# A hypergraph convolution kernel: the 0/1 incidence matrix is turned by a transposing DMA instead of by four matmuls

## The chip, the core and the metric

The kernel runs on one core of a Trainium2 chip. The metric is the device time of one execution in microseconds (us), of which several were taken. Engine names as in the profile: PE is the tensor engine, DVE the vector engine, ACT the scalar engine, POOL the GpSimd engine, and SP the engine that here only issues DMAs.

## The reference

The sizes here are N = 32 samples, each with 256 nodes, 256 hyperedges and 256 features; the hidden width is 512. All data are fp32. The layer is used twice, with a layer norm between, and a residual and a second norm behind:

```
def hypergraph_conv(x, adj, W, b):
    H = (adj != 0).astype(x.dtype)             # [N,256,256], 0 or 1
    w = adj.reshape(N, -1)[:, :C]              # first row of adj
    xw = einsum('ncd,hd->nch', x, W)
    Dn = einsum('nce,ne->nc', H, w);  Dn = where(Dn > 0, 1/Dn, 0)
    Be = H.sum(axis=1);               Be = where(Be > 0, 1/Be, 0)
    m = Be[:, :, None] * einsum('nce,nch->neh', H, xw)
    return Dn[:, :, None] * einsum('nce,neh->nch', H, m) + b

h = layer_norm(relu(hypergraph_conv(x, adj, W1, b1)), gamma, beta)
y = hypergraph_conv(h, adj, W2, b2) + x
out = layernorm(x + y)
```

## The kernel before

For each sample the kernel first builds one 256x256 matrix A = H diag(Be) H^T, and then both convolutions are products with A. Every fp32 operand of a matmul is split into a high and a low part (`_hi`, `_lo`), which are multiplied apart. The contraction of A is over the hyperedges, so H is needed with the hyperedges on the partitions. That is the tile `ht`, the turned H.

The steps for sample j that the change and the prediction touch:

- SP loads `adj_in[j % 2]` (256 KB, `load_adj`, L298).
- DVE makes `h`, 0 or 1 in bf16, 128 partitions x 512 (`incidence`, L682).
- PE turns `h` in four 128x128 matmuls with an identity into the PSUM tile `ts` (`transpose_h`, L341).
- ACT copies `ts` to `ht` in two halves and sums its rows on the way, which gives the edge degrees `edge_n` (`incidence` of ACT, L836).
- DVE bounds and inverts the degrees (`edge_guard` L700, `edge_recip` L704). POOL multiplies them into `hb_hi` and `hb_lo` (L963, L978); for sample 0 alone DVE makes `hb_lo` (L717).
- PE multiplies `ht` with these (`build_a`, L355 and L357). ACT and DVE split the product into `a_hi`, `a_lo` (L865, L644).
- PE forms A x (`aggregate_x`, L372 and L377), whose result is split into `p_hi` (ACT, L870) and `p_lo` (DVE, L724). PE multiplies it with W1 (`hidden`, L388 and L393). Then follow the turning of `r` by PE (L402), the product with W2 (`project`, L414 and L419), and the product with A (`aggregate_y`, L431 and L436).

The order of the work is written by hand. Each engine has a function `slot(m, j)` with its steps of one slot; a slot works on four samples at different stages: j-2 leaves, j is in the middle, A of j+1 is built, and `h` and `ht` of j+2 are made. Each engine executes its own list strictly in that order and waits on semaphores. Slots run from -2 to 33; slots 4 to 29 are a hardware loop of two slots per turn on most engines. Within slot j the orders that matter are:

- PE: `hidden(j)`, `aggregate_y(j-1)`, `build_a(j+1)`, `transpose_r(j)`, `transpose_h(j+2)`, `aggregate_x(j+1)`, `project(j)`.
- DVE: `incidence(j+2)` near the start; `edge_guard(j+2)` and `edge_recip(j+2)` behind the splitting of `r`; then the output of `project(j)` and `split_p(j+1)`.
- ACT: `a_high(j+1)`, `r_high(j)`, `deviations(j)`, `incidence(j+2)`, `p_high(j+1)`, then `double`, `y_high`, `normalise`.
- SP: load of adj for j+4 once `h` of j+2 is done, load of x for j+3, store of sample j-2. All DMAs of the kernel go through SP.

Ahead of slot -2, SP issues eleven loads (L298 to L313 and L294): adj, x, the weights and the rows of the parameters.

Of the kernel before, what the change touches and what calls it, by code (L numbers as in the profile page):

```python
# [32 lines left out]
ACT = mybir.ActivationFunctionType  # L33
F32 = mybir.dt.float32
F32R = mybir.dt.float32r
BF16 = mybir.dt.bfloat16
AX_X = mybir.AxisListType.X

P = 128
# [5 lines left out]
def hypergraph_resnorm_kernel(nc, x, adj, W1, b1, gamma, beta, W2, b2, out):  # L45
    N, C, DI = x.shape
    DH = W1.shape[0]
    DO = W2.shape[0]
    CT, ET, DT, HT_, OT = C // P, C // P, DI // P, DH // P, DO // P
# [6 lines left out]
    with ExitStack() as ctx:  # L56
        def sb(name, shape, dt=F32):
            return ctx.enter_context(nc.sbuf_tensor(name, shape, dt))

        def bank(name, shape):  # L60
            return ctx.enter_context(nc.psum_tensor(name, shape, F32))

        def sem(name):
            return ctx.enter_context(nc.semaphore(name))


        ident = sb("ident", [P, P])
        ident_b = sb("ident_b", [P, P], BF16)
        ones = sb("ones", [P, P])
        eps = sb("eps", [P, 1])  # L70
        w1_in = sb("w1_in", [P, HT_, DI])
# [23 lines left out]
        adj_in = [sb(f"adj_in{j}", [P, CT, C]) for j in range(2)]  # L95
# [5 lines left out]
        node_inv = [sb(f"node_inv{j}", [P, CT]) for j in range(2)]  # L101


        h = sb("h", [P, CT, C], BF16)
        ht = sb("ht", [P, ET, C], F32R)
        edge_n = sb("edge_n", [P, ET])
        edge_n1 = sb("edge_n1", [P, ET])
# [33 lines left out]
        ys = [bank(f"ys{t}", [P, 512]) for t in range(2)]  # L141
        aps = bank("aps", [P, CT, 512])
        qs = bank("qs", [P, 512])
        ts = ctx.enter_context(nc.psum_tensor("ts", [P, 1024], BF16))
        z_ps = zr
        r_ps = [b[:, :].rearrange("p (k c) -> p k c", k=2) for b in zr]
        y_ps = [b[:, 0:DO] for b in ys]
# [1 line left out]
        d_ps = aps[:, :, C:C + 2]  # L149
        p_ps = aps[:, 0, :].rearrange("p (k c) -> p k c", k=DT)  # L150
        q_ps = qs[:, :].rearrange("p (t o) -> p t o", t=CT)
        t_ps = ts[:, 0:ET * C].rearrange("p (k c) -> p k c", k=ET)
        w1_ps = zr
        w2_ps = [b[:, :].rearrange("p (k o) -> p k o", k=2) for b in ys]
        wcol_ps = qs[:, DO:DO + ET * N].rearrange("p (k n) -> p k n", k=ET)
# [11 lines left out]
        s_ones = sem("s_ones_made")  # L167
        s_const = sem("s_const_made")
# [23 lines left out]
        out_stored = [sem(f"out_stored{j}") for j in range(2)]  # L192
        h_done = sem("h_done")
        edge_w_done = sem("edge_w_done")
        T_done = sem("T_done")
        A_tile = sem("A_tile")
        P_done = sem("P_done")
        Z_tile = sem("Z_tile")
# [3 lines left out]
        ht_tile = sem("ht_tile")  # L202
# [39 lines left out]
        def known(m, j):  # L242

            return not isinstance(m, int) or 0 <= 2 * m + j < N

        def number(m, j):

            return 2 * m + j if isinstance(m, int) else None

        def ones_(m, j):  # L250

            return 2 * m + (j + 1)

        def tiles(m, j, t):

            return 4 * m + (2 * j + t + 1)

        def loads(m, j):

            return 16 * m + 16 * (j // 2 + 1)  # L260

        def wait(eng, s, value):

            if not isinstance(value, int) or value > 0:
                eng.wait_ge(s, value)

        def run(eng, slot, setup=None, ahead=2):

            slot(-1, 0)
            if setup:
                setup()
            slot(-1, 1)
            for m in range(2):
                slot(m, 0)
                slot(m, 1)
            whole = (N - ahead) // 2
            with eng.Fori(2, whole) as m:
                slot(m, 0)  # L280
                slot(m, 1)
            for m in range(whole, N // 2):
                slot(m, 0)
                slot(m, 1)
            slot(N // 2, 0)
            slot(N // 2, 1)
# [3 lines left out]
        @block.sync  # L290
        def _(sp):
            def load_x(m, j):
                if known(m, j):
                    sp.dma_start(x_in[j % 2][:, :, :], x_rows[2 * m + j]).then_inc(x_loaded[j % 2], 16)  # L294

            def load_adj(m, j):
                if known(m, j):
                    sp.dma_start(adj_in[j % 2][:, :, :], adj_rows[2 * m + j]).then_inc(adj_loaded[j % 2], 16)  # L298

            def rows(a):  # L300

                return a.rearrange("(a d) -> a d", a=1).broadcast_to([P, a.shape[0]])

            load_adj(0, 0)
            sp.dma_start(wrow_in[:, :], adj[:, 0, :]).then_inc(s_wrow, 16)
            load_x(0, 0)
            sp.dma_start(w1_in[:, :, :], W1.rearrange("(k p) d -> p k d", p=P)).then_inc(s_w1, 16)
            sp.dma_start(w2_in[:, :, :], W2.rearrange("(k p) h -> p k h", p=P)).then_inc(s_w2, 16)
            sp.dma_start(gamma_all[:, :], rows(gamma)).then_inc(s_gamma, 16)
            load_adj(0, 1)  # L310
            sp.dma_start(b2_all[:, :], rows(b2)).then_inc(s_b2, 16)
            sp.dma_start(b1_all[:, :], rows(b1)).then_inc(s_b1, 16)
            sp.dma_start(beta_all[:, :], rows(beta)).then_inc(s_beta, 16)  # L313
            load_x(0, 1)

            def slot(m, j):
                if known(m, j + 4) and known(m, j + 2):
                    wait(sp, h_done, ones_(m, j + 2))
                    load_adj(m, j + 4)
                if known(m, j + 3) and known(m, j + 1):  # L320
                    wait(sp, x_hi_done, ones_(m, j + 1))
                    wait(sp, x_lo_done, ones_(m, j + 1))
                    wait(sp, x2_done, ones_(m, j + 1))
                    load_x(m, j + 3)
                if known(m, j - 2):
                    wait(sp, out_tile, tiles(m, j - 2, 1))
                    sp.dma_start(out_rows[2 * m + (j - 2)], out_sb[j % 2][:, :, :]) \
                      .then_inc(out_stored[j % 2], 16)

            run(sp, slot, ahead=4)  # L330
            sp.wait_ge(out_stored[0], 16 * (N // 2))
            sp.wait_ge(out_stored[1], 16 * (N // 2))

        @block.tensor
        def _(pe):
            def transpose_h(m, j):
                wait(pe, h_done, ones_(m, j))
                wait(pe, ht_tile, tiles(m, j - 1, 1))
                for t in range(CT):
                    for k in range(ET):  # L340
                        ins = pe.transpose(t_ps[:, k, t * P:(t + 1) * P], h[:, t, k * P:(k + 1) * P],  # L341
                                           ident_b[:, :])
                ins.then_inc(T_done, 1)

            def build_a(m, j):

                wait(pe, hb_hi_done, ones_(m, j))
# [117 lines left out]
            def setup_beta():  # L465

                pe.wait_ge(s_brep, OT)
                for o in range(OT):
                    ins = pe.transpose(beta_ps[:, o * P:(o + 1) * P], beta_rep[:, o, :], ident[:, :])
                ins.then_inc(s_bT, 1)  # L470

            def slot(m, j):
                if known(m, j):
                    if number(m, j) == 0:
                        pe.wait_ge(s_w1h, DT)
                        pe.wait_ge(s_w1l, DT)
                    hidden(m, j)
                if number(m, j) == 0:
                    setup_w2()
                if known(m, j - 1):  # L480
                    if number(m, j) == 1:
                        pe.wait_ge(s_bw2, 1)
                    aggregate_y(m, j - 1)
                if known(m, j + 1):
                    build_a(m, j + 1)
                if known(m, j):
                    transpose_r(m, j)
                if known(m, j + 2):
                    transpose_h(m, j + 2)
                if known(m, j + 1):  # L490
                    aggregate_x(m, j + 1)
                if number(m, j) == 0:
                    setup_beta()
                    pe.wait_ge(s_w2h, 2)
                    pe.wait_ge(s_w2l, 2)
                if known(m, j):
                    project(m, j, 0)
                    project(m, j, 1)

            pe.wait_ge(s_const, 3)  # L500
            run(pe, slot, setup)

        @block.vector
        def _(dve):
# [173 lines left out]

            def incidence(m, j):
                wait(dve, adj_loaded[j % 2], loads(m, j))  # L680
                wait(dve, T_done, ones_(m, j - 1))
                dve.tensor_scalar(h[:, :, :], adj_in[j % 2][:, :, :], 0.0, None,  # L682
                                  ALU.not_equal).then_inc(h_done, 1)

            def edge_weight(m, j):
# [124 lines left out]
        def _(act):  # L810
# [17 lines left out]
            def incidence(m, j, k):  # L828

                if k == 0:  # L830
                    wait(act, T_done, ones_(m, j))
                    wait(act, A_tile, tiles(m, j - 1, 1))
                    wait(act, hb_lo_done, ones_(m, j - 1))
                    wait(act, hb_hi_done, ones_(m, j - 1))
                    wait(act, edge_n1_done, ones_(m, j - 1))
                act.activation(ht[:, k, :], t_ps[:, k, :], ACT.Copy,  # L836
                               accum_out=edge_n[:, k:k + 1]).then_inc(ht_tile, 1)

            def y_high(m, j, t):
# [82 lines left out]
                    normalise(m, j - 2, 0)  # L922
                    normalise(m, j - 2, 1)

            act.wait_ge(s_const, 3)

            act.activation(sd[:, :], ones[:, 0:2 * CT], ACT.Sqrt, bias=eps[:, 0:1]).then_inc(s_root, 1)
            act.wait_ge(s_root, 1)
# [3 lines left out]
        def _(pool):  # L932
# [93 lines left out]
            pool.memset(eps[:, :], EPS).then_inc(s_const, 1)  # L1026
            pool.wait_ge(s_const, 2)
            pool.wait_ge(s_ones, 1)
            pool.tensor_copy(ident_b[:, :], ident[:, :]).then_inc(s_const, 1)
            run(pool, slot)  # L1030


# [23 lines left out]
```

## Time and profile before

| | |
|---|---|
| time, median of 3 executions | 362.69 us (362.04 to 364.03) |
| profiled execution, span from first to last instruction | 359.8 us |
| PE busy | 342.3 us (95%) |
| PE weight load busy | 321.2 us (89%) |
| DVE busy | 319.3 us (89%) |
| ACT busy | 244.4 us (68%) |
| POOL busy | 217.5 us (60%) |
| share of the chain that ended last | PE 91%, DVE 4%, DMA 2% |

For the profiled execution only its span is at hand. The median is 2.9 us above that span; sums are made against the span, and 2.9 us is added to compare with the median. A busy PE is overlapped matmuls, so the share of busy time says less than what PE waits for.

### The profile page before, as it was taken

How to read it: one execution, taken by the hardware profiler on the slowest of the kernel's cores; microseconds unless marked ns; L12 is line 12 of the kernel's file. 1: busy time of each engine (PE TensorE's matmuls, PEld its weight loads, DVE VectorE, ACT ScalarE, POOL GpSimd, SP SyncE). 2: the span in 40 equal slices, each digit the busy share in tenths (PEclk: the TensorE clock that was granted, in tenths of full speed). 3: DMA queues.
4: the chain of work that ended last, by engine and by line, in shares of the span. 5: the costliest groups of instructions: out<-in, count | busy, mean ns of one | idle time of the engine just before them, and what ended most of it. 6: DMA issues, size and time to landing. Idle time of an engine off the chain costs nothing.

```text
span 359.8 us, 9927 instructions
## 1 busy us (share of the span) xinstructions
PE 342.3 (95%) x2580; PEld 321.2 (89%) x2580; DVE 319.3 (89%) x1082; ACT 244.4 (68%) x588; POOL 217.5 (60%) x268
## 2 busy tenths in 40 slices
PE   2899999999999999999999999999999999999982
PEld 2689999999999999999999999999999999999971
DVE  4899899989989999998989999998999999899874
ACT  3576566777766767776676777667776776677644
POOL 3756765755676575567657555765665567566430
PEclk9999999999999999999999999999999999999998
DMA  8622232131222112122321212222132222110002
GB/s 242 155 60 60 60 89 68 51 91 58 87 87 87 59 57 87 62 83 87 87 66 51 87 58 87 87 87 78 47 79 73 72 87 87 58 55 3 31 30 87
DMA packets 15260, 27.31 MB, mean 76 GB/s; under 512 B 1648, under 2 KB 2320, under 8 KB 15248
## 3 DMA queue, kind: packets, MB, share of 16 engines
q1 hardware_dynamic: 15248, 27.17, 24.6%
q8 instruction: 5, 0.08, 0.1%
q14 instruction: 7, 0.06, 0.1%
HBM read 18.78 MB, written 8.39 MB: 75 GB/s over the span
## 4 chain that ended last, share of the span: by engine, by line
PE 91%; DVE 4%; DMA 2%; issue 1%; ACT 1%; SPq 0%; ACTq 0%; DVEq 0%
PE zr L388 16%; PE ys L414 16%; PE aps L372 9%; PE ys L419 8%; PE zr L393 8%; PE qs L431 8%; PE zr L402 7%; PE aps L355 4%; PE aps L357 4%; PE aps L377 4%; PE qs L436 4%; PE ts L341 2%; DMA w_in<-in_L_gnn_W_dram 2%; DVE r_lo L637 1%; PE zr L450 1%
## 5 line engine op out<-in xcount | busy, mean ns | idle before, releaser
L963 POOL TENSOR_TENSOR hb_hi<-ht,edge_inv 128x512 fp32r<-128x512 f32 x32 | 33.4, 1043 | 76.7 <-DVE edge_inv L704 76.7
L986 POOL TENSOR_TENSOR x_lo<-x_in,x_hi 128x512 fp32r<-128x512 f32 x32 | 41.2, 1289 | 36.4 <-ACT x_hi L882 36.4
L414 PE MATMUL ys<-w_hi,r_hi 128*128 128x256 f32 x256 | 62.4, 279 | 0.5 <-ACT r_hi L853 0.5
L414 PE MATMUL ys<-w_lo,r_hi 128*128 128x256 f32 x256 | 62.2, 278 | 0.0
L842 ACT CAST y_hi<-y 128x256 fp32r<-128x256 f32 x64 | 26.0, 407 | 52.0 <-DVE y L656 52.0
L848 ACT ACTIVATE r<-v 128x512 f32<-128x512 f32 x64 | 40.3, 630 | 26.9 <-DVE v L555 26.8
L956 POOL TENSOR_TENSOR y_lo<-y,y_hi 128x256 fp32r<-128x256 f32 x64 | 47.2, 738 | 15.1 <-ACT y_hi L842 14.6
L561 DVE BATCH_NORM_STATS2 st<-r 128x6 f32<-128x512 f32 x64 | 44.1, 689 | 9.1 <-ACT r L848 8.8
L555 DVE SCALAR_TENSOR_TENSOR v<-zr,node_inv,b_all 128x512 f32<-128x512 f32 x64 | 47.6, 744 | 4.8 <-PE zr L393 1.3
L388 PE MATMUL zr<-w_hi,p_hi 128*128 128x512 f32 x128 | 50.7, 396 | 0.8 <-ACT p_hi L870 0.8
L388 PE MATMUL zr<-w_lo,p_hi 128*128 128x512 f32 x128 | 50.5, 394 | 0.0
L414 PEld LDWEIGHTS ys<-w_hi,r_hi 128*128 128x128 f32 x256 | 48.1, 188 | 0.8 <-issue 0.8
L414 PEld LDWEIGHTS ys<-w_lo,r_hi 128*128 128x128 f32 x256 | 48.0, 188 | 0.0
L656 DVE SCALAR_TENSOR_TENSOR y<-ys,rstd,beta_w 128x256 f32<-128x256 f32 x64 | 30.9, 483 | 13.0 <-PE ys L419 11.4
L637 DVE TENSOR_TENSOR r_lo<-zr,r_hi 128x512 fp32r<-128x512 f32 x64 | 42.1, 659 | 0.0
L419 PE MATMUL ys<-w_hi,r_lo 128*128 128x256 f32 x256 | 40.7, 279 | 0.4 <-DVE r_lo L637 0.2
L995 POOL TENSOR_TENSOR res<-x,b_all 128x512 f32<-128x512 f32 x32 | 41.0, 1281 | 0.0
L853 ACT CAST r_hi<-zr 128x512 fp32r<-128x512 f32 x64 | 34.4, 591 | 9.0 <-PE zr L402 9.0
L393 PE MATMUL zr<-w_hi,p_lo 128*128 128x512 f32 x128 | 40.2, 395 | 0.0
L978 POOL TENSOR_TENSOR hb_lo<-ht,edge_inv_lo 128x512 fp32r<-128x512 f32 x31 | 39.9, 1288 | 0.1
L876 ACT ACTIVATE out_sb<-t_sb,shift,rstd 128x256 f32<-128x256 f32 x64 | 35.0, 594 | 4.2 <-DVE shift L622 4.2
L372 PE MATMUL aps<-a_hi,x_hi 128*128 128x256 f32 x128 | 35.5, 300 | 0.3 <-issue 0.3
(89 smaller groups left out, 967.3 us busy)
## 6 DMA issues: line engine op xcount, KB each, us to landing
adj_in<-in_adj_dram SPq DMA_DIRECT2D x32, 256.0 KB, 2.7
x_in<-in_x_dram SPq DMA_DIRECT2D x32, 256.0 KB, 2.6
out_dram<-out_sb SPq DMA_DIRECT2D x32, 256.0 KB, 2.0
w_in<-in_L_gnn_W_dram SPq DMA_DIRECT2D x2, 512.0 KB, 6.1
gamma_all<-in_L_gnn_gamma_dram SPq DMA_DIRECT2D x1, 256.0 KB, 6.6
b_all<-in_L_gnn_b_dram SPq DMA_DIRECT2D x1, 256.0 KB, 8.0
beta_all<-in_L_gnn_beta_dram SPq DMA_DIRECT2D x1, 256.0 KB, 8.1
b_all<-in_L_gnn_b_dram SPq DMA_DIRECT2D x1, 128.0 KB, 7.8
```

The source lines that it names most:

```text
L372: pe.matmul(p_ps[:, k, :], xx[:, t, at], a_hi[n][:, t, :], start=(t == 0 and xx is x_hi), stop=False)
L388: pe.matmul(z_ps[t][:, :], p_hi[:, k, at], w[:, k, :], start=(k == 0 and w is w1_hi), stop=False)
L393: ins = pe.matmul(z_ps[t][:, :], p_lo[:, k, at], w1_hi[:, k, :], start=False, stop=(k == DT - 1))
L414: pe.matmul(y_ps[t], r_hi[:, k, at], w[:, k, :], start=(k == 0 and w is w2_hi), stop=False)
L419: ins = pe.matmul(y_ps[t], r_lo[:, k, at], w2_hi[:, k, :], start=False, stop=(k == HT_ - 1))
L555: dve.scalar_tensor_tensor(v[:, t, :], z_ps[t][:, :], node_inv[j % 2][:, t:t + 1], b1_all[:, :], ALU.mult, ALU.add).then_inc(v_tile, 1)
L561: dve.bn_stats(st[:, t, :], r[:, t, :]).then_inc(st1_tile, 1)
L637: dve.tensor_tensor(r_lo[:, 2 * k:2 * k + 2, :], r_ps[k], r_hi[:, 2 * k:2 * k + 2, :].bitcast(F32), ALU.subtract).then_inc(r_lo_tile, 1)
L848: act.activation(r[:, t, :], v[:, t, :], ACT.Relu).then_inc(r_tile, 1)
L956: pool.tensor_tensor(y_lo[:, t, :], y[:, t, :], y_hi[:, t, :].bitcast(F32), ALU.subtract).then_inc(y_lo_tile, 1)
L986: pool.tensor_tensor(x_lo[:, :, :], x_in[j % 2][:, :, :], x_hi[:, :, :].bitcast(F32), ALU.subtract).then_inc(x_lo_done, 1)
L995: pool.tensor_tensor(res[j % 2][:, :, :], x2[:, :, :], b2_all[:, :].unsqueeze(1).broadcast_to([P, CT, DO]), ALU.add).then_inc(res_done, 1)
```

## The change

Both the four matmuls and their PSUM tile go. `h` gets two buffers, and a new tile pair `h_cols`, in SBUF, receives the turned matrix from one transposing DMA per sample, which SP issues. ACT reads `h_cols` in place of `ts`. The wait for the turned matrix is in the same place of ACT's list as before.

```
-        h = sb("h", [P, CT, C], BF16)
+        h = [sb(f"h{j}", [P, CT, C], BF16) for j in range(2)]
+        h_cols = [sb(f"h_cols{j}", [P, CT, ET, P], BF16) for j in range(2)]
...
+            def turn_h(m, j):
+                sp.dma_start_transpose(h_cols[j % 2][:, :, :, :].rearrange("p t k c -> p (t k) c"),
+                                       h[j % 2][:, :, :].rearrange("p t e -> p (t e)")) \
+                  .then_inc(h_turned[j % 2], 16)
...
-                if known(m, j + 4) and known(m, j + 2):
+                if known(m, j + 2):
+                    wait(sp, ht_tile, tiles(m, j, 1))
                     wait(sp, h_done, ones_(m, j + 2))
-                    load_adj(m, j + 4)
+                    if known(m, j + 4):
+                        load_adj(m, j + 4)
+                    turn_h(m, j + 2)
...
-            def transpose_h(m, j):
-                wait(pe, h_done, ones_(m, j))
-                wait(pe, ht_tile, tiles(m, j - 1, 1))
-                for t in range(CT):
-                    for k in range(ET):
-                        ins = pe.transpose(t_ps[:, k, t * P:(t + 1) * P], h[:, t, k * P:(k + 1) * P],
-                                           ident_b[:, :])
-                ins.then_inc(T_done, 1)
...
                 wait(dve, adj_loaded[j % 2], loads(m, j))
-                wait(dve, T_done, ones_(m, j - 1))
-                dve.tensor_scalar(h[:, :, :], adj_in[j % 2][:, :, :], 0.0, None,
+                wait(dve, h_turned[j % 2], loads(m, j - 2))
+                dve.tensor_scalar(h[j % 2][:, :, :], adj_in[j % 2][:, :, :], 0.0, None,
                                   ALU.not_equal).then_inc(h_done, 1)
...
-                    wait(act, T_done, ones_(m, j))
+                    wait(act, h_turned[j % 2], loads(m, j))
...
-                act.activation(ht[:, k, :], t_ps[:, k, :], ACT.Copy,
+                act.activation(ht[:, k, :].rearrange("p (t c) -> p t c", t=CT), h_cols[j % 2][:, :, k, :], ACT.Copy,
                                accum_out=edge_n[:, k:k + 1]).then_inc(ht_tile, 1)
```

On PE, in slot 1, the end of `transpose_r` and the start of `aggregate_x` before the change (`zr0` and `zr1` take the turned `r`):

```order
L402 MATMUL zr0<-ident,r 128x128 [waits r_tile]
L402 MATMUL zr0<-ident,r 128x128
L402 MATMUL zr1<-ident,r 128x128 x2
L341 MATMUL ts<-ident_b,h 128x128 [waits ht_tile,h_done]
L341 MATMUL ts<-ident_b,h 128x128 x3
L372 MATMUL aps<-a_hi0,x_hi 128x256 [waits a_lo_tile,a_hi_tile,node_w_tile,x_lo_done,x_hi_done]
```

The same place after the change:

```order
L399 MATMUL zr0<-ident,r 128x128 [waits r_tile]
L399 MATMUL zr0<-ident,r 128x128
L399 MATMUL zr1<-ident,r 128x128 x2
L369 MATMUL aps<-a_hi0,x_hi 128x256 [waits a_lo_tile,a_hi_tile,node_w_tile,x_lo_done,x_hi_done]
```

The four matmuls between the two steps are gone, and `aggregate_x` stands directly behind `transpose_r`; nothing else on PE moved.

On SP, the end of the loads at the program's start and the first slots before the change:

```order
L312 DMA b1_all<-in_L0_gnn_b1_dram 128x512
L313 DMA beta_all<-in_L0_gnn_beta_dram 128x512
L294 DMA x_in1<-in_x_dram 128x512
L298 DMA adj_in0<-in_adj_dram 128x512 [waits h_done]
L298 DMA adj_in1<-in_adj_dram 128x512 [waits h_done]
L294 DMA x_in0<-in_x_dram 128x512 [waits x2_done,x_lo_done,x_hi_done]
```

The same place after the change:

```order
L315 DMA b1_all<-in_L0_gnn_b1_dram 128x512
L316 DMA beta_all<-in_L0_gnn_beta_dram 128x512
L292 DMA x_in1<-in_x_dram 128x512
L296 DMA adj_in0<-in_adj_dram 128x512 [waits h_done]
L299 DMA_TRANSPOSE h_cols0<-h0 128x4x128
L296 DMA adj_in1<-in_adj_dram 128x512 [waits h_done]
L299 DMA_TRANSPOSE h_cols1<-h1 128x4x128
L292 DMA x_in0<-in_x_dram 128x512 [waits x2_done,x_lo_done,x_hi_done]
```

The turning of sample 0 is the thirteenth DMA that SP issues: behind the eleven first loads and the load of adj for sample 2. In every later slot that loads adj, the turning stands directly behind that load.

## Rows read from the trace of the kernel before

**Rows 1.** The page, its span and part 1: busy us (share) xinstructions.
```profile
span 359.8 us, 9927 instructions
PE 342.3 (95%) x2580; PEld 321.2 (89%) x2580; DVE 319.3 (89%) x1082; ACT 244.4 (68%) x588; POOL 217.5 (60%) x268
```

**Rows 2.** Busy us of each engine, 60 to 320 us; PEclk, DMA share, GB/s behind.
```profile
60.00:320.00 260.00, 260.00 (x1997) 246.22 (x1996) 238.50 (x821) 186.54 (x449) 164.66 (x198) 1.00 0.24 74
```

**Rows 3.** The chain of waits in 60 to 320 us, shares by line.
```profile
by line: PE ys L414 17.8%; PE zr L388 17.6%; PE aps L372 9.5%; PE zr L393 9.0%; PE ys L419 8.8%; PE qs L431 8.7%; PE zr L402 8.4%; PE aps L355 4.6%; PE aps L357 4.6%; PE aps L377 4.5%; PE qs L436 4.4%; PE ts L341 2.1%
```

**Rows 4.** The chain's pieces in one slot: start us, us, what.
```profile
189.42 0.87 PE zr L402 x8
190.29 0.22 PE ts L341 x4
190.51 0.52 PE aps L372 x4
...
191.27 0.47 PE aps L372 x4
```

**Rows 5.** DMA issues, all of the execution: KB each, median us from issue to landing.
```profile
adj_in<-in_adj_dram SPq DMA_DIRECT2D x32, 256.0 KB, 2.7
...
out_dram<-out_sb SPq DMA_DIRECT2D x32, 256.0 KB, 2.0
```

**Rows 6.** SP in the same slot: start us, us, line, operation.
```profile
186.48 0.35 SPq L327 DMA_DIRECT2D out_dram<-out_sb  x1
187.38 0.33 SPq L298 DMA_DIRECT2D adj_in<-in_adj_dram  x1
```

**Rows 7.** ACT in the same slot.
```profile
191.53 0.38 ACT L836 ACTIVATE ht<-ts 128x256 fp32r<-128x256 bf16 x1
...
192.16 0.20 ACT L836 ACTIVATION_READ_ACCUMULATOR ht<-ts 128x1 f32 x1
192.26 0.59 ACT L870 CAST p_hi<-aps 128x512 fp32r<-128x512 f32 x1
```

**Rows 8.** DVE in the same slot.
```profile
186.01 0.41 DVE L682 TENSOR_SCALAR h<-adj_in 128x512 bf16<-128x512 f32 x1
...
189.84 0.15 DVE L662 TENSOR_REDUCE node_w<-aps 128x1 f32<-128x2 f32 x1
...
192.89 0.16 DVE L700 TENSOR_SCALAR edge_n<-edge_n 128x2 f32<-128x2 f32 x1
...
196.43 0.41 DVE L682 TENSOR_SCALAR h<-adj_in 128x512 bf16<-128x512 f32 x1
```

**Rows 9.** SP at the program's start; the second row joins two issues.
```profile
6.17 0.69 SPq L294 DMA_DIRECT2D x_in<-in_x_dram  x1
6.90 4.91 SPq L298 DMA_DIRECT2D adj_in<-in_adj_dram  x2
```

**Rows 10.** L298 in 6 to 9 us alone, the issue at 6.90.
```profile
DMA to landing us min/median/max: 8.3/8.3/8.3
```

**Rows 11.** Sample 0, from the turning to the first matmul of build_a.
```profile
4.12 0.58 PE L341 MATMUL ts<-ident_b,h 128*128 128x128 bf16 x4 [4.12 <-DVE h L682]
5.44 0.20 ACT L836 ACTIVATION_READ_ACCUMULATOR ht<-ts 128x1 f32 x1
9.37 0.17 DVE L694 TENSOR_SCALAR hb_hi<-edge_w 128x4 fp32r<-128x4 f32 x1
9.69 0.56 PE L355 MATMUL aps<-hb_hi,ht 128*128 128x258 f32 x1
```

**Rows 12.** Sample 1 at the start, on DVE and ACT.
```profile
11.03 0.42 DVE L682 TENSOR_SCALAR h<-adj_in 128x512 bf16<-128x512 f32 x1
12.73 0.20 ACT L836 ACTIVATION_READ_ACCUMULATOR ht<-ts 128x1 f32 x1
14.69 0.69 DVE L724 TENSOR_TENSOR p_lo<-aps,p_hi 128x512 fp32r<-128x512 f32 x1 [0.17 <-ACT p_hi L870]
```

More of the change, by code:

```diff
@@ L67, in hypergraph_resnorm_kernel @@
         ident = sb("ident", [P, P])
-        ident_b = sb("ident_b", [P, P], BF16)
         ones = sb("ones", [P, P])
@@ L143, in hypergraph_resnorm_kernel @@
         qs = bank("qs", [P, 512])
-        ts = ctx.enter_context(nc.psum_tensor("ts", [P, 1024], BF16))
         z_ps = zr
@@ L151, in hypergraph_resnorm_kernel @@
         q_ps = qs[:, :].rearrange("p (t o) -> p t o", t=CT)
-        t_ps = ts[:, 0:ET * C].rearrange("p (k c) -> p k c", k=ET)
         w1_ps = zr
@@ L194, in hypergraph_resnorm_kernel @@
         edge_w_done = sem("edge_w_done")
-        T_done = sem("T_done")
+        h_turned = [sem(f"h_turned{j}") for j in range(2)]
         A_tile = sem("A_tile")
@@ L487, in slot @@
                     transpose_r(m, j)
-                if known(m, j + 2):
-                    transpose_h(m, j + 2)
                 if known(m, j + 1):
@@ L498, in slot @@
                     project(m, j, 1)
-            pe.wait_ge(s_const, 3)
+            pe.wait_ge(s_const, 2)
             run(pe, slot, setup)
@@ L923, in slot @@
                     normalise(m, j - 2, 1)
-            act.wait_ge(s_const, 3)
+            act.wait_ge(s_const, 2)
+            act.wait_ge(s_ones, 1)
             act.activation(sd[:, :], ones[:, 0:2 * CT], ACT.Sqrt, bias=eps[:, 0:1]).then_inc(s_root, 1)
@@ L1028, in _ @@
             pool.wait_ge(s_ones, 1)
-            pool.tensor_copy(ident_b[:, :], ident[:, :]).then_inc(s_const, 1)
             run(pool, slot)
```

## The prediction, written before the changed kernel ran

> **What bounds the kernel now.** I read the page's first part, then the busy time of the steady stretch, then the chain of waits there, and last the program's start. The span is 359.8 us [rows 1]; the median of the runs shown is 362.69, so 2.9 us lie around the span, and I add them at the end. In the steady stretch, 60 to 320 us, PE is busy for all 260.00 us at the full granted clock, while DVE has 238.50, ACT 186.54 and POOL 164.66 [rows 2]. The reader should see that there is no hole on PE, and that DVE, at 92%, comes close behind. The chain of waits says the same: all of its lines over this stretch are PE's, and the four turning matmuls, L341, hold 2.1% of it [rows 3]. So time taken off PE shortens a slot as long as DVE and ACT can follow, and anything that is late for PE costs in full. The start is another regime. There PE is fed by a chain through DMA, ACT, DVE and POOL, for two samples.
>
> **The gain on PE.** In one slot the chain gives the group 0.22 us: it starts at 190.29, and L372 follows at 190.51 [rows 4]. The first L372 x4 takes 0.52 us and the second 0.47 [rows 4]; the 0.05 between them may be a cost of the change from the bf16 group to the fp32 one, or not, so the gain lies between 0.22 and 0.27 per slot. A slot takes 196.43 - 186.01 = 10.42 us by the distance of two `h` on DVE [rows 8], and 2.1% of it is 0.22 [rows 3]. I take 0.23. The group stands in slots -2 to 29; in slots 1 to 29 it is on PE's full stretch. 29 x 0.23 = **-6.7 us** (-6.4 to -7.8).
>
> Can PE take it? With the group gone, L372 could start at 190.29. It waits for `node_w`, which DVE ends at 189.84 + 0.15 = 189.99 [rows 8]. That leaves 0.3 us by the chain's times, enough for 0.23. ACT reads SBUF in place of PSUM in the same two instructions; it is 28% idle in the steady stretch [rows 2], and I give that nothing. If it did cost 0.1 us twice, it would still lie in the 0.5 us between ACT's end of `ht` and DVE's use of it, below. The lost identity copy and the PSUM tile are worth nothing.
>
> **The new path in the steady slots.** What takes the group's place is h done, SP, DMA, ACT. The store before it is issued at 186.48, and the adj load at 187.38 for 0.33 [rows 6]; `h` is done at 186.01 + 0.41 = 186.42 [rows 8]. So the turning is issued at about 187.8, 1.4 us after `h`. ACT begins `ht` at 191.53 [rows 7], 3.7 us later, which will be 3.5 in a slot that is 0.2 shorter. Then ACT ends `ht` at 192.36 and DVE uses it at 192.89 [rows 7, 8], another 0.5. So a landing up to **4.0 us** after issue costs nothing on DVE. Behind `ht` on ACT stands `p_hi`, and behind `edge_guard` on DVE stand the output of `project` and `p_lo`, for which PE waits in `hidden`; that is who is late if the landing is.
>
> No row shows a transposing DMA. The nearest are a load of 256 KB that lands in 2.7 us and a store of 256 KB in 2.0 [rows 5]; the turning moves 128 KB. It stands behind the adj load, issued 0.4 us earlier, whose landing at 190.1 is the earliest end if the engines serve in order: 2.3 us from issue. From below 2.0. From above: it starts to move only when the load ahead has landed and then needs a load's whole time, 187.38 + 2.7 + 2.7 = 192.8, or 5.0 us. I take 2.9, nearer to the lower end, since in rows 5 half the bytes of either neighbour move and no HBM write is in it. Then it is **hidden, 0 us**, with 1.1 us to spare.
>
> A figure of the Trainium skill speaks against this. Its page "VectorE: DVE Perf Modes", sections "The three transpose paths" and "Rules for kernel authors", puts one 128x128 bf16 transpose at 390 ns on TensorE and 1309 ns by the DMA's crossbar, and advises TensorE where a PSUM destination will do. Four in series would be an estimated 5.2 us, over the 4.0 us of cover; by the row of the loads it is under it. No row here shows which holds.
>
> **The start.** This is the part that decides. Before, PE turned sample 0 at 4.12 to 4.70, and ACT had `ht` at 5.44 + 0.20 = 5.64 [rows 11]. Now the turning waits in SP's list. SP issues the last of the eleven loads at 6.17 and then the adj load of sample 2 at 6.90 [rows 9], which lands 8.3 us later, at **15.2** [rows 10], since eleven loads stand ahead of it. The turning follows it and cannot be issued before about 7.9. If the DMA engines work through SP's transfers in order, it lands after 15.2; I add 0.8 for its own data and take 16.0. Bounds: 15.2 from below in this order; from above its own full 2.7 after the landing, 17.9. If it is not held by the loads at all, 7.9 + 2.0 = 9.9.
>
> (The Trainium skill, "DMA: Bandwidth & Descriptors", section "Queues, rings and completion order", states that each DMA engine consumes the descriptors of one issuing queue in ring order. The 8.3 us of the adj load against the 2.7 of a load on a quiet queue agree with it. By that rule the landing is after 15.2 and not 9.9.)
>
> What hangs on it: everything but the W1 transposes. ACT, whose first work is `ht`; DVE, which has `edge_guard` next and `hb_lo`, `edge_w` and W1's low part behind it; POOL, with `hb_hi` and W2's products. From `ht` done (5.64) to the first matmul of `build_a` (9.69) is 4.05 us, all of it DVE's list up to 9.54 and the step to PE [rows 11], so it moves as a whole. Shift: 16.0 - 4.70, less 0.05 of slack, = **+11.25 us** (+10.5 to +13.2; +5.2 if unblocked).
>
> Sample 1 comes on top. `h` is done at 11.45 (+ shift), and ACT had `ht` at 12.93 [rows 12], 1.5 later. Now: 0.5 us for the adj load's issue, 2.9 for the turning, 0.85 for ACT's two halves as in rows 7 (191.53 to 192.36), so 4.2 later, 2.7 more. Behind it on DVE stand the degrees, the sums of W2 and `p_lo` (14.69 [rows 12]), for which `hidden` of sample 0 waits; there is 0.1 us of slack. **+2.6 us** (0 if something else covers it, +4.7 with a landing in 5.0). Sample 2 has slack: its slot is long already. The end is unchanged: slots 30 to 33 turned nothing.
>
> **Sum.** 359.8 - 6.7 + 11.25 + 2.6 + 0 = 367.0 us of span, and 367.0 + 2.9 = **369.8 us**, 2% slower. The likeliest case's own range, from its bounds, is 365.5 to 374.
>
> **Rivals.**
> 1. *The landing is exposed in every slot* (0.25). From the issue of the turning the cycle closes over DVE: `h` 0.41, 1.4 to the issue, T, 0.85 on ACT, and 196.43 - 192.89 = 3.54 from `edge_guard` to the next `h` [rows 6 to 8], so a slot takes 6.2 + T. This passes the 10.2 us of PE when T is over 4.0, and decides from there. With T = 5.0 a slot takes 11.2; where SP gets to it sooner, less, say 10.9 on average. 29 x (10.9 - 10.42) = +14, the start +13.2 + 4.7: 359.8 + 14 + 17.9 + 2.9 = 394.6. For it: the price is unseen, and the transfer stands behind a load. Against it: bytes are few, and the DMA share is 0.24 [rows 2]. (The 5.2 us estimated from the Trainium skill's "VectorE: DVE Perf Modes" above would fall under this rival, at about 400 us.)
> 2. *The start is not blocked* (0.09). The turning lands at 9.9: 359.8 - 6.7 + 5.2 + 2.6 + 2.9 = 363.8. For it: it reads no HBM. Against it: the 8.3 us of the load directly ahead.
> 3. *Faster: the delay of the start is covered and the PE gain stays* (0.06). One mechanism: the turning of sample 0 passes the loads' backlog (9.9, as in rival 2) and that of sample 1 lies beside the shifted POOL work, so it adds nothing; the gain is 0.27 per slot. 359.8 - 7.8 + 5.2 + 2.9 = 360.1. It decides when the start moves by less than 6 us, i.e. a landing of sample 0 before 10.7. Against it as against rival 2.
> 4. *The change does not do what it says* (0.02, split to the others): it is one DMA and no matmul, by the order above, so no.
>
> **How the numbers follow.** The forecast case holds 0.58. A measurement of this kernel can tell about 0.5%, 1.8 us. Below 360.9: rival 3 mostly, 0.06. Within 360.9 to 364.5: most of rival 2 and a tail of the first case, 0.08. Above: 0.86. The range must leave out at most 0.2: it starts at 362.5, under rival 2, leaving out 0.06, and ends at 386, which takes in landings of 4 to 4.6 us and leaves out 0.14, the upper part of rival 1.
>
> **What would show it.** After: L341 gone and the distance of two `h` in the steady stretch 10.2 us; PE still busy 260 of 260. ACT's `ht` starts right behind `sd` with no wait for the DMA. At the start: DVE waits some 12 us for `edge_n` and PE's first L355 (now L352) starts at about 21 us and not 9.7; `p_lo` of sample 0 at about 28.5. The issues' table gives the turning's landing: 2 to 4 us median, its first over 7. I am wrong if the first lands before 11 us (then about 364 or less), or if the median is over 4 us and ACT waits for `h_cols` in each slot (then far above 374).

## The result: 3.2% slower, and where the time lies

| | before | after |
|---|---|---|
| time, median (4 executions each) | 362.54 us | 374.39 us |
| ratio of after to before, 95% interval | | 1.032 (1.030 to 1.034) |
| span of the profiled execution | 359.8 us | 371.9 us |

The forecast was 369.8 us. The page of the changed kernel, its span, part 1 and the issues of two kinds of DMA (KB where known, median us from issue to landing):

```profile
span 371.9 us, 9726 instructions
...
PE 343.1 (92%) x2452; PEld 317.9 (85%) x2452; DVE 318.7 (86%) x1082; ACT 246.9 (66%) x588; POOL 216.9 (58%) x267
...
adj_in<-in_adj_dram SPq DMA_DIRECT2D x32, 256.0 KB, 2.8
...
h_cols<-h SPq DMA_TRANSPOSE x32, 3.0
```

The turning lands in 3.0 us by the median; 2.9 was taken. The busy times of DVE and POOL are those of [rows 1] within 0.6 us. The 12.1 us between the spans are in the start. After, in order of time, SP's last load and its turning, then ACT, DVE and PE of sample 0 (start us, us, engine, line; in brackets the idle time before and what ended it):

```profile
6.76 1.29 SPq L296 DMA_DIRECT2D adj_in<-in_adj_dram  x1
8.09 2.31 SPq L299 DMA_TRANSPOSE h_cols<-h  x1
15.96 0.42 ACT L831 ACTIVATE ht<-h_cols 128x256 fp32r<-128x256 bf16 x1 [13.20 <-DMA h_cols<-h]
...
16.68 0.19 ACT L831 ACTIVATION_READ_ACCUMULATOR ht<-h_cols 128x1 f32 x1
...
17.50 0.16 DVE L706 TENSOR_TENSOR edge_inv_lo<-edge_inv,edge_inv_hi 128x2 f32<-128x2 f32 x1
...
20.41 0.55 PE L352 MATMUL aps<-hb_hi,ht 128*128 128x258 f32 x1 [11.18 <-DVE hb_hi L689]
```

These answer to [rows 9, 11]. `ht` is done at 16.87 where it was 5.64, and `build_a` starts at 20.41 where it was 9.69, 10.7 us late. Sample 1 adds more (these answer to [rows 12]):

```profile
21.37 0.41 DVE L677 TENSOR_SCALAR h<-adj_in 128x512 bf16<-128x512 f32 x1
...
24.97 0.42 ACT L831 ACTIVATE ht<-h_cols 128x256 fp32r<-128x256 bf16 x1 [2.10 <-DMA h_cols<-h]
...
27.38 0.68 DVE L719 TENSOR_TENSOR p_lo<-aps,p_hi 128x512 fp32r<-128x512 f32 x1
```

`p_lo` is 27.38 - 14.69 = 12.7 us late. The `h` made in slot 1 starts at 28.60 before and at 41.17 after, 12.6 us apart, and the same distance at the end of the kernel is 12.1. So nearly nothing came back. In the steady slots, ACT does not wait for the DMA, as one slot shows (these answer to [rows 6 to 8]; the slot of the `h` that before starts at 186.01 is the next one, from 198.10):

```profile
187.71 0.41 DVE L677 TENSOR_SCALAR h<-adj_in 128x512 bf16<-128x512 f32 x1
...
194.56 0.16 DVE L695 TENSOR_SCALAR edge_n<-edge_n 128x2 f32<-128x2 f32 x1
...
198.10 0.41 DVE L677 TENSOR_SCALAR h<-adj_in 128x512 bf16<-128x512 f32 x1
```

```profile
188.94 0.34 SPq L296 DMA_DIRECT2D adj_in<-in_adj_dram  x1
189.33 1.20 SPq L299 DMA_TRANSPOSE h_cols<-h  x1
```

```profile
192.91 0.30 ACT L854 ACTIVATE sd<-mv,eps 128x4 f32<-128x4 f32 x1
193.13 0.42 ACT L831 ACTIVATE ht<-h_cols 128x256 fp32r<-128x256 bf16 x1
```

The turning is issued at 189.33 and needed at 193.13, 3.8 us later, and ACT goes from `sd` to `ht` without a wait. So the cover is real. (One landing between 60 and 320 us took longer, 4.2 us from its issue at 84.75, and ACT waited 0.45 us for it.) But the slot did not get shorter. Over 16 slots, from the `h` at 114.49 us:

```profile
114.49 0.41 DVE L677 TENSOR_SCALAR h<-adj_in 128x512 bf16<-128x512 f32 x1
...
281.74 0.41 DVE L677 TENSOR_SCALAR h<-adj_in 128x512 bf16<-128x512 f32 x1
```

(281.74 - 114.49) / 16 = 10.45 us per slot. The same 16 slots before, 102.39 to 269.64 us, give 10.45 as well. **The 0.22 us per slot that the four matmuls held in the chain of waits did not come free.** PE's weight loads show where they stayed. Before, from `transpose_r` to `aggregate_x` (in the slot behind that of [rows 4]; PEld is the track of the weight loads, one for each matmul):

```profile
199.55 0.90 PEld L402 LDWEIGHTS zr<-ident,r 128*128 128x128 f32 x8
200.42 0.32 PEld L341 LDWEIGHTS ts<-ident_b,h 128*128 128x128 bf16 x4
200.70 0.19 PEld L372 LDWEIGHTS aps<-a_hi,x_hi 128*128 128x128 f32 x1
```

After, the same place in a slot of the same stretch:

```profile
201.24 0.90 PEld L399 LDWEIGHTS zr<-ident,r 128*128 128x128 f32 x8
202.37 0.19 PEld L369 LDWEIGHTS aps<-a_hi,x_hi 128*128 128x128 f32 x1 [0.23 <-issue]
```

From the start of the first to the start of `aggregate_x` it is 1.15 us before and 1.13 after: four matmuls less, 0.02 us saved, and 0.23 us of idle time behind which the profile finds no releaser ("issue"). The changed kernel has two kinds of slot in turn, and this is one. The next slot is of the other kind:

```profile
211.75 0.90 PEld L399 LDWEIGHTS zr<-ident,r 128*128 128x128 f32 x8
212.77 0.19 PEld L369 LDWEIGHTS aps<-a_hi,x_hi 128*128 128x128 f32 x1
```

Here it is 1.02 us, where before has 1.15 in both kinds, so 0.13 us are saved. They are lost again in `project`: from its first weight load to the first of `hidden` it is 2.83 us in one slot before (202.10 to 204.93) and 2.72 in the next (212.61 to 215.33), but 2.83 in every slot after. The loads are the same and there is no idle time between them; why they run closer together in every other slot before stays open. The larger loss is the idle time ahead of `aggregate_x`. In that gap PE's sequencer is at work. The instructions recorded for the helper line that waits, between 201.9 and 202.4 us (name, count, duration in ns, start us):

```profile
L263 PEldq EVENT_SEMAPHORE  x2: 51/51/51, 202.0 to 202.3; - x2
...
L263 PEldq ALU_OP  x2: 32/32/32, 202.1 to 202.2; - x2
```

In the hardware loop a wait is for a value that depends on the sample, so the sequencer works it out in a register (ALU_OP) before it waits (EVENT_SEMAPHORE). `aggregate_x` has five waits, some of them of this kind. Before, the four matmuls were already in PE's queue meanwhile.

But the waits are not passed as soon as PE comes to them. One of the five is for `x_lo`, which POOL makes:

```profile
200.67 1.29 POOL L982 TENSOR_TENSOR x_lo<-x_in,x_hi 128x512 fp32r<-128x512 f32 x1 [1.26 <-ACT x_hi L877]
```

It ends at 201.96. PE's first wait in this gap is on record 0.04 us later, and the first weight load of `aggregate_x` starts at 202.37, 0.41 us behind `x_lo`. That distance is 0.41 us in every slot between 118 and 290 us, of either kind. In between stand the two register instructions and the wait for `node_w`, which is reached at 202.3 though `node_w` was done at 202.08. So two things follow one another in the gap: late data, and the handling of the waits behind it. The four matmuls had covered both.

### The profile page after: what moved, and what is told of

The parts are those of the page before. It is cut to its first block, busy times and chain, and to the rows that moved or that the text cites. A ratio compares the mean times of both kernels' runs of the same rounds, so it can differ in the third digit from the quotient of the medians.

```text
span 371.9 us, 9726 instructions
## 1 busy us (share of the span) xinstructions
PE 343.1 (92%) x2452; PEld 317.9 (85%) x2452; DVE 318.7 (86%) x1082; ACT 246.9 (66%) x588; POOL 216.9 (58%) x267
## 4 chain that ended last, share of the span: by engine, by line
PE 76%; DVE 9%; issue 6%; ACT 3%; DMA 2%; SPq 2%; DVEq 1%; ACTq 0%
PE ys L411 16%; PE zr L385 13%; PE aps L369 10%; PE ys L416 8%; PE zr L390 6%; PE qs L428 6%; PE zr L399 5%; PE aps L374 4%; PE aps L352 3%; PE aps L354 3%; PE qs L433 3%; DMA h_cols<-h 2%; DVE v L550 2%; ACT r L843 2%; DVE a_lo L639 2%
## 5 line engine op out<-in xcount | busy, mean ns | idle before, releaser
L411 PE MATMUL ys<-w_hi,r_hi 128*128 128x256 f32 x256 | 63.2, 280 | 0.5 <-ACT r_hi L848 0.5
L411 PE MATMUL ys<-w_lo,r_hi 128*128 128x256 f32 x256 | 63.1, 279 | 0.0
L385 PE MATMUL zr<-w_hi,p_hi 128*128 128x512 f32 x128 | 51.5, 402 | 0.8 <-ACT p_hi L865 0.8
L385 PE MATMUL zr<-w_lo,p_hi 128*128 128x512 f32 x128 | 51.4, 401 | 0.0
L352 PE MATMUL aps<-hb_hi,ht 128*128 128x258 f32 x128 | 32.8, 288 | 11.2 <-DVE hb_hi L689 11.2
L369 PE MATMUL aps<-a_hi,x_hi 128*128 128x256 f32 x128 | 36.4, 305 | 1.0 <-ACT a_hi L860 0.6
```

Source lines behind the costliest of these rows:

```text
L352: pe.matmul(aps[:, t, 0:C + 2], ht[:, k, at], hb_hi[:, k, :], start=(k == 0), stop=False)
L369: pe.matmul(p_ps[:, k, :], xx[:, t, at], a_hi[n][:, t, :], start=(t == 0 and xx is x_hi), stop=False)
L385: pe.matmul(z_ps[t][:, :], p_hi[:, k, at], w[:, k, :], start=(k == 0 and w is w1_hi), stop=False)
L411: pe.matmul(y_ps[t], r_hi[:, k, at], w[:, k, :], start=(k == 0 and w is w2_hi), stop=False)
```

## The experiments

Theory A: the loss is the start, and the DMA costs the steady slots nothing. Theory C: the matmuls' 0.22 us hid the waits ahead of `aggregate_x`. Rivals: the gain is eaten by data that arrives late (D), or by the DMA's traffic (E).

### Samples 0 and 1 turned by PE: the start

```
+                if number(m, j + 2) in (0, 1):
+                    transpose_h(m, j + 2)      # PE, into a bank of ys
                 if known(m, j + 1):
                     aggregate_x(m, j + 1)
```

> The changed kernel, but samples 0 and 1 are still turned by matmuls on PE (into a bank that is free then), samples 2 to 31 by the DMA. Theory A (the whole loss is the start, where sample 0's turning waits behind the loads, 12 us; the steady slots are as long as before): time of before, 362 to 363 us. Rival B (half of the loss lies in the steady slots): about 368. If the gain that I forecast on PE were hidden under the start's loss, it would be 356.

Measured: 364.05 us, ratio 1.004 (1.000 to 1.008), span 362.2; single executions from 362.0 to 371.1. The start's loss is gone: 10 of the 12 us. The slots are at 10.46 us, from 103.98 to 271.30. What may spread the times is told further below.

### Sample 0's turning from ACT's queue

```
+                if number(m, j) == 0 and k == 0:
+                    wait(act, h_done, 1)
+                    act.dma_start_transpose(h_cols[0]..., h[0]...).then_inc(h_turned[0], 16)
```

> The changed kernel, but the turning of sample 0 alone is issued from ACT's own DMA queue, as soon as h is done, instead of from SP's. Theory A (it is SP's queue order that holds it until 16 us): it lands near 7 us, the start is 9 us shorter, the kernel takes 365 to 366 us. Rival (the 16 DMA engines are full and whoever asks late is served late): it lands near 15 us and the time stays at 374.

Measured: 372.31 us (1.024 to 1.028), 2 us under the changed kernel. The rival was right. ACT of this kernel:

```profile
3.92 1.50 ACTq L828 DMA_TRANSPOSE h_cols<-h  x1
14.71 0.42 ACT L837 ACTIVATE ht<-h_cols 128x256 fp32r<-128x256 bf16 x1 [11.95 <-DMA h_cols<-h]
```

It was issued 4.2 us earlier, from a queue that held nothing else, and landed 10.8 us later. The queues between 8 and 14 us, q1 being SP's and q10 ACT's (packets, MB, share of the 16 engines):

```profile
q1 hardware_dynamic: 634, 1.02, 81.3%
q10 hardware_dynamic: 542, 0.13, 14.5%
```

Nearly all of its 544 packets of 256 bytes ran in these 6 us, beside SP's loads on engines that were 96% busy together, and the first of them started 4.2 us after the issue, the engines being 98% busy from 3.9 to 8.1 us. So my picture of one queue that works in order was too narrow: an empty queue helps only by 1.2 us where the 16 engines are shared and full.

### The turning ahead of most loads

```
             (load of W1)
+            wait(sp, h_done, 1)
+            turn_h(0, 0)
             (loads of W2, gamma, adj, b2, b1, beta, x)
```

> The changed kernel, but SP issues the turning of sample 0 directly behind the loads of adj, x and W1, as soon as h is done, and the seven other loads after it. Theory A2 (what delays it is the bytes of loads in the 16 DMA engines, from whichever queue): only 1 MB stands ahead of it, it lands near 8 us in place of 16, the start is 8 us shorter, 366 to 367 us. If a transposing DMA is slow beside any load, whatever its place, it lands over 11 us and the time stays above 369.

Measured: 367.30 us (1.010 to 1.015). SP and ACT:

```profile
4.00 1.30 SPq L299 DMA_TRANSPOSE h_cols<-h  x1
```

```profile
8.03 0.42 ACT L834 ACTIVATE ht<-h_cols 128x256 fp32r<-128x256 bf16 x1 [5.27 <-DMA h_cols<-h]
```

It landed 3.9 us after its issue, in place of 7.8, and 8 us earlier in all. ACT's queue had issued it at the same time, 3.92 us, but with all the loads issued beside it. So what counts is how many bytes of loads stand ahead of it or beside it. Moving one DMA in the list is worth 7 us.

### The loop written out, after and before

```
-            with eng.Fori(2, whole) as m:
-                slot(m, 0)
-                slot(m, 1)
-            for m in range(whole, N // 2):
+            for m in range(2, N // 2):
```

> The changed kernel with its loop written out, so that every wait is on a constant and no engine computes a wait's value in a register. Theory C (the four matmuls hid the 0.3 us that PE's sequencer needs to work out the waits ahead of aggregate_x; without them it shows and eats the gain): the slots fall from 10.45 to about 10.22 us, 374.4 goes to about 368.5. Rival D (the slot is bound by a chain through x_lo, a_lo and node_w, that is by data that comes late): no change, 374.

> The control for the one above: the kernel before with its loop written out. By theory C the matmuls hide the waits, so the slots stay at 10.45 us and the time at 362 to 363 us. If it gets faster by as much as the changed kernel does when written out, the loop costs both the same and theory C falls.

Measured: 371.14 us (1.021 to 1.027) for the changed kernel, and 362.43 us (0.998 to 1.001) for the one before. The same 16 slots, after and then before, both written out:

```profile
114.56 0.42 DVE L673 TENSOR_SCALAR h<-adj_in 128x512 bf16<-128x512 f32 x1
...
279.18 0.41 DVE L673 TENSOR_SCALAR h<-adj_in 128x512 bf16<-128x512 f32 x1
```

```profile
102.86 0.41 DVE L678 TENSOR_SCALAR h<-adj_in 128x512 bf16<-128x512 f32 x1
...
270.12 0.41 DVE L678 TENSOR_SCALAR h<-adj_in 128x512 bf16<-128x512 f32 x1
```

10.29 us per slot after, 10.45 before. Written out, taking the four matmuls away does save 0.16 us; in the loop it saves nothing. The kernel before gains nothing from being written out, so the loop cost it nothing. It is the loop that eats the gain, as theory C has it. But writing it out takes the register work from every engine and not from PE alone, so these two runs do not rule out D. The trace of the changed kernel, written out, shows what moved:

```profile
199.18 1.29 POOL L978 TENSOR_TENSOR x_lo<-x_in,x_hi 128x512 fp32r<-128x512 f32 x1 [1.01 <-ACT x_hi L873]
```

```profile
199.99 0.90 PEld L395 LDWEIGHTS zr<-ident,r 128*128 128x128 f32 x8
200.91 0.19 PEld L365 LDWEIGHTS aps<-a_hi,x_hi 128*128 128x128 f32 x1
```

From the start of `transpose_r`, `x_lo` ends 0.48 us later, where in the loop it takes 0.61 to 0.73. POOL starts it 0.08 us behind the end of ACT's `x_hi`; in the loop it needs 0.22 to 0.24, with register instructions of its own. And `x_lo` no longer comes last: `node_w` does, which ends at 200.75, 0.16 us ahead of the load. So D has a part too: in the loop `x_lo` is 0.13 to 0.25 us later, and PE's own waits come on top. The time fell by 3 us and not by 6, since only 0.16 of the 0.22 us came back and two slots were 0.85 longer; see below.

### Four matmuls that do nothing, put back

```
+                if known(m, j + 2):
+                    (4 x) pe.transpose(t_ps[...], ident_b[:, :], ident_b[:, :])
                 if known(m, j + 1):
                     aggregate_x(m, j + 1)
```

> The changed kernel, with its loop and its DMA, and four bf16 matmuls of the identity with itself, into the PSUM bank that the change set free, at the place where the four turning matmuls stood. Nothing reads them. Theory C (in the loop the four matmuls cost nothing, since PE's sequencer works out the next step's waits meanwhile): the time of the changed kernel, 374 to 375 us, slots 10.45. If PE's work alone set the slot, it would be 29 x 0.22 = 6.4 us more, 381.

Measured: 375.34 us (1.032 to 1.036). PE's weight loads at the same place:

```profile
203.72 0.90 PEld L402 LDWEIGHTS zr<-ident,r 128*128 128x128 f32 x8
204.59 0.32 PEld L491 LDWEIGHTS ts<-ident_b 128*128 128x128 bf16 x4
204.86 0.19 PEld L372 LDWEIGHTS aps<-a_hi,x_hi 128*128 128x128 f32 x1
```

1.14 us from first to last, as with the real ones. The slots stay at 10.45 (116.95 to 284.21 us). Four matmuls that no one needs cost nothing here. They would cover late data as well as the handling of waits, so this run does not choose between C and D. The 1 us more in time is the start, where SP issued the first turning at 9.3 in place of 8.1.

### No turning at all

ACT reads `h[j % 2]` in place of `h_cols`, and SP issues no turning.

> The changed kernel without any turning: ACT reads h itself, as it lies, so the product is formed with H in place of its transpose; neither the four matmuls nor the DMA is there. Theory C (PE's waits ahead of aggregate_x, no longer hidden): the start is that of before and the slots in the loop are still 10.45 us, so 362 to 363 us. Rival E (the DMA's traffic slows the steady slots): the slots become 10.22 us and the time 356.

Measured: 362.34 us (0.998 to 1.000), slots of 10.46 us. With neither matmuls nor DMA the kernel takes what it took before. The DMA's traffic costs the steady slots nothing (E falls), and in this loop the whole turning was free to begin with. Here too the first load of `aggregate_x` stands 0.41 us behind the end of `x_lo` in every slot between 118 and 290 us.

### A x in the free PSUM bank

```
-        p_ps = aps[:, 0, :].rearrange("p (k c) -> p k c", k=DT)
+        ps = bank("ps", [P, 512])
+        p_ps = ps[:, :].rearrange("p (k c) -> p k c", k=DT)
...
                 wait(pe, a_hi_tile, tiles(m, j, 1))
-                wait(pe, a_lo_tile, tiles(m, j, 0))
-                wait(pe, node_w_tile, tiles(m, j, 0))
```

The wait for `a_lo` now stands ahead of the first matmul that reads it, four matmuls later; the one for `node_w` is gone.

> The changed kernel with its loop, but the product A x goes to the PSUM bank that the change set free, so that aggregate_x no longer waits for a_lo and node_w of the first half before it starts; two of its five waits fall away, the one on a_lo moves four matmuls later. Theory C (the processing of several waits stands before aggregate_x): most of the gain comes back, 0.15 us per slot, 370 us. Rival (the last to arrive is x_lo of POOL, and what matters is that alone): no change, 374.

Measured: 382.13 us (1.050 to 1.059), 8 us slower than the changed kernel. Neither theory had this. The trace gave a third, F. In 13 slots `h` on DVE took about twice or three times its 0.41 us; one of them, in slot 1, is as long in the kernel before (0.98 us). DVE and POOL in one of them:

```profile
199.69 1.27 DVE L676 TENSOR_SCALAR h<-adj_in 128x512 bf16<-128x512 f32 x1
```

```profile
199.61 1.07 POOL L973 TENSOR_TENSOR hb_lo<-ht,edge_inv_lo 128x512 fp32r<-128x512 f32 x1
```

POOL's `hb_lo` had started 0.08 us before `h`, and `h` ended 0.28 us after it. In the kernel before, `h` starts at 186.01 [rows 8] and `hb_lo` at 186.03, 0.02 us behind; there `h` takes 0.41 and `hb_lo` 1.29. The profiles of all runs agree. Where `hb_lo` had started 0.04 to 0.08 us before `h`, in 26 slots, `h` took 1.27 or 1.28 us and `hb_lo` 1.04 to 1.07; where `h` started before `hb_lo` or at most 0.01 us behind, in over 250 slots, `h` took 0.41 or 0.42 us and `hb_lo` 1.24 to 1.32. (Four of the 13 long `h`, of 0.93 to 0.97 us, start 0.05 to 0.12 us behind the start of POOL's `y_lo` instead.) So the one that starts first keeps its time, and the other gets longer. The slot with `h` at 1.27 us is 0.81 us longer here (11.17 against 10.36) and 0.85 in the written-out kernel. So a change that shifts DVE against POOL by a few hundredths of a microsecond can switch this on. It took 2 x 0.85 us from the written-out kernel, and it may be what spread the times of the first experiment: its profile, of an execution of 363.99 us, has two such slots, and the long executions have no profile.

### The bank, and hb_lo held until h is done

```
                 if known(m, j + 1) and i != -1:
+                    if known(m, j + 2):
+                        wait(pool, h_done, ones_(m, j + 2))
                     hb_low(m, j + 1)
```

> The kernel with A x in the free PSUM bank once more, and one wait more on POOL: hb_lo starts only when h of the slot is done. Theory F (where POOL's hb_lo starts before DVE's h, h takes 1.27 in place of 0.41 us, and the slot with it is 0.85 longer; that is why the bank made it slower): no h over 1 us in the steady slots, and what the bank is worth shows: 10.25 to 10.3 us per slot, 369 to 370 us. If the bank itself is what costs: 382 as without the wait.

Measured: 370.58 us (1.019 to 1.026), slots of (277.62 - 112.20) / 16 = 10.34 us, no slow `h` in them. Theory F holds: one wait more on POOL is worth 11.6 us against the run without it. And with two waits fewer ahead of `aggregate_x` the slots in the loop are 0.11 us shorter. POOL and PE in one of them:

```profile
197.49 1.28 POOL L981 TENSOR_TENSOR x_lo<-x_in,x_hi 128x512 fp32r<-128x512 f32 x1 [0.87 <-ACT x_hi L876]
```

```profile
199.00 0.19 PEld L368 LDWEIGHTS ps<-a_hi,x_hi 128*128 128x128 f32 x1 [0.16 <-issue]
```

The load stands 0.23 us behind the end of `x_lo`, where it was 0.41 with all five waits. These 0.18 us are PE's part alone, as theory C has it, for `a_lo` and `node_w` had been done before PE came to their waits.

### All together

Three changes on the changed kernel; the second kernel has the hold as well, without the bank; the third has all four.

> Three things together on the changed kernel: samples 0 and 1 turned by matmuls, the loop written out, the product A x in the free PSUM bank. If the start's loss and the waits are the whole story, the start is that of before and each of 29 slots is 0.2 us shorter: 356 to 357 us, faster than both kernels. Each h of DVE that runs 1.27 in place of 0.41 us beside POOL's hb_lo adds 0.85.

Measured: 362.89 us (0.997 to 1.001). Calm stretches ran at 10.24 us per slot, but 11 steady slots had an `h` of 1.27 us. 11 x 0.63 us (10.87 in place of 10.24) is 6.9, about the 6.6 us by which the last kernel below is faster.

> The changed kernel with samples 0 and 1 turned by matmuls, the loop written out and POOL's hb_lo held until h is done; A x stays in its old bank. Theories A, C and F together: the start of before, 10.28 us per slot, no slow h: 362.6 - 29 x 0.17 = 357.7 us.

Measured: 358.03 us (0.984 to 0.988), 10.29 us per slot.

> The one above with A x in the free PSUM bank as well. Slots of 10.24 us, as in the calm stretch of the run without the hold: 362.6 - 29 x 0.22 = 356.2 us, faster than both kernels. If the hold delays build_a (it waits for hb_lo), PE waits there and the gain is lost.

Measured: **356.29 us (0.980 to 0.983)**, the fastest. Its slots are (265.54 - 101.64) / 16 = 10.24 us, and `h` and `hb_lo` stand one behind the other:

```profile
193.82 0.42 DVE L690 TENSOR_SCALAR h<-adj_in 128x512 bf16<-128x512 f32 x1
```

```profile
194.32 1.04 POOL L994 TENSOR_TENSOR hb_lo<-ht,edge_inv_lo 128x512 fp32r<-128x512 f32 x1 [0.44 <-DVE h L690]
```

## Why the prediction was right in the whole and wrong in a step

- **PE gain, -6.7 us: wrong, -0.5.** This is the step that failed. I read the group's 0.22 us in the chain of waits as time on the path. In the loop it was cover for the late `x_lo` and for the waits of the next step. From `h` of slot 1 to the end the distance to the kernel before fell from 12.6 to 12.1 us, and all of it in the slots ahead of the loop, where waits are on constants. The room that I found, from `node_w` done at 189.99 to 190.29, left out `x_lo` and what PE's sequencer needs behind its end:

```profile
188.59 1.29 POOL L986 TENSOR_TENSOR x_lo<-x_in,x_hi 128x512 fp32r<-128x512 f32 x1 [1.26 <-ACT x_hi L882]
190.30 0.19 PEld L372 LDWEIGHTS aps<-a_hi,x_hi 128*128 128x128 f32 x1
```

  `x_lo` ended at 189.88. By the 0.41 us of the changed kernel, `aggregate_x` could not load before 190.29, and before the change it loaded at 190.30, so in that slot there was no room at all. In the other kind of slot there was 0.13 us of it, which `project` lost. That the loop is the cause is shown by the written-out kernels (10.29 and 10.45 us), that PE's waits are a part of it by the bank with two waits fewer (0.23 in place of 0.41 us). How the rest divides between POOL's register work and PE's was not tried apart, nor register arithmetic against the number of waits.
- **Landing in 2.9 us, hidden in each slot: right but for one slot** (3.0 by the median, a single landing of 4.2 with 0.45 us of wait on ACT, and no difference with the turning left out).
- **First landing at 16.0 us: right** (8.09 + 7.8 = 15.9). The reason given was half right: the loads ahead delay it, but not by the order of one queue alone, as ACT's queue showed (14.7).
- **Shift of the start, +11.25: 11.2 at `ht`, 10.7 at `build_a`.** DVE made up 0.5 us; `edge_inv_lo` took 0.91 us before, beside POOL, and 0.16 now.
- **Sample 1, +2.6: 2.0.** From `h` done to `ht` done 4.1 us in place of 1.5, but `p_lo` is 12.7 us late where `build_a` of sample 0 was 10.7. Together 12.6 us at slot 1, for 13.85 forecast.
- **Sum.** 359.8 + 12.6 - 0.5 = 371.9. Two errors of opposite sign, 1.2 too much for the start and 6.2 too much gain, and 5 us are left. The direction and most of the size come from the start, whose mechanism was right in the main. That the time still lies within the range is luck as far as PE's gain goes: the range was wide on its upper side for late landings, which did not come, and not for a gain that fails; it is 0.4 us above the likeliest case's own 374. Rivals 1, 2 and 3 did not occur: the landings in the loop were 3.0 us by the median, and the start was blocked.

## What to carry to other kernels

Before you count a group of matmuls as saved, list every input that the next step waits for, with its end, and look at what the sequencer does behind the last of them. Here a short group cost nothing ahead of a step with five waits, and its removal gained nothing until the waits were fewer or on constants. A transfer that is free in the steady state can be dear at the start, where it queues behind every load; keep the old path for the first samples or issue it ahead of what is needed later. And when a small change makes a tuned kernel slower for no reason in its own path, compare durations of the same instruction on DVE beside POOL before you doubt the change.

## What the runs showed of the hardware

- The transposing DMA of 128 x 512 bf16 from SBUF to SBUF lands in 2.5 us at the least and 3.0 behind a 256 KB load. It holds SP's queue for 1.20 us, where a plain load holds it for 0.33. The estimate of 5.2 us from the Trainium skill, "VectorE: DVE Perf Modes", section "The three transpose paths" (1309 ns for each 128x128) does not hold here: the sum of four in series is over the measured 3.0 us.
- A DMA from an empty queue was not served early while the 16 engines were full: 10.8 us from issue to landing, 3.9 with most of the loads issued behind it.
- On PE, the first weight load behind the last input came 0.41 us after it with five waits in the loop, 0.23 with three, and 0.16 with five waits on constants.
- DVE's fp32 to bf16 `h` and POOL's `hb_lo` do not run side by side at full speed: 0.41 us for `h` where it starts first or at most 0.01 us behind, 1.27 where `hb_lo` has started 0.04 us or more before it.
